# A fused perceiver layer on one core: the softmax behind the loop divided after the mix, and another order there

## The chip, the cores and the metric

The kernel runs on one core of a Trainium2 chip. The metric is the time of one execution on the device in microseconds (us), the median of several runs. The profile is one execution taken by the hardware profiler.

## The reference

The input x is 16 sequences of 64 rows of 512 numbers; the context is 16 sequences of 1601 rows. Three sublayers follow each other, each added to its input after a layer norm:

```python
x = x + xattn(layernorm(x), ctx, ctx)   # q, k, v projections, one head of 512, softmax over the 1601 context rows
x = x + attn(layernorm(x))              # 16 heads of 32, through latent maps, rotation of q and k, causal softmax over 64 rows
x = x + ffn(layernorm(x))               # two ternary-weight linears with 8-bit activations, gelu between, width 2048
```

In `ffn` each row is divided by its absolute maximum, scaled to 127 and rounded before either linear. The rounding is done with an added constant (ROUND), so a pass that scales and adds and a second one that subtracts and clips make up a quantising.

## The kernel before, in words

Two sequences are a pair: 128 rows, one per partition. There are NP = 8 pairs. The loop (L589 on TensorE, L857 on ScalarE, L1234 on VectorE, L258 on SyncE) has eight passes. Pass i does the cross attention of pair i, the self attention of pair k = i - 1 and the feed-forward of pair j = i - 2. Behind the loop stand the self attention of the last pair (k = 7) and the feed-forwards of the last two (ja = 6, jb = 7), and on TensorE also the output product of pair 5 (`f_out_part`, L445), whose hidden half is done in the last pass.

Every engine runs its own list of instructions in the order written; semaphores (`wait_ge`, `then_inc`) join them. Nothing else sets the order.

- In a pass, `score` (L369) makes the 1601 scores of each row, ScalarE exponentiates them, `probs` (L400) turns them, and `values` (L387) multiplies them with 13 blocks of the context. The blocks come through a ring of six slots (`val_ring`), loaded by SyncE (`load_vals`, L213) as slots come free. Each block is four matmul instructions in the trace, two side by side in halves of the array.
- Self attention: `a_turn_x`, `a_latent` (products with the latent weights), `rotate` on VectorE (L1064), `a_turn` (transposes), `a_query`, `a_scores`, then the masks and maxima, the exponentials on ScalarE, the sums and `att_norm` (L1120), which divides the 128x1024 probabilities, then `a_probs` (transposes), copies by `att_out` on ScalarE and on VectorE, `a_mix` (L518, probabilities times values), `mix_out` (copy on ScalarE, L848), `a_out` (output product, L530) and `add_x2` (L1130).
- Behind the loop this softmax runs in two halves of eight heads. The first half has eight small exponentials that also give the sums (L838); the second is one exponential over shifted scores (L930) and a sum on VectorE (`att_sum`, L1116).
- Feed-forward: `norm_x2`, `quant_x2` (L995, L1005), `f_turn`, `f_hidden` (four products), `hidden_out` (VectorE, L1022, reads the bank, scales, adds the bias), `gelu` (ScalarE), `hidden_max`, `hidden_scale` (L1331), scale and round in halves (L1339, L1345), `f_turn_hidden` (L436), copies of the turned halves, and the output product. For the last pair that is `f_out_columns` (L454), by column halves, so that the final add (L1396) and store can start with the first.
- All feed-forwards share the buffer `f_arena`: hidden values in its front, the quantised rows, the quantised hidden values and their transposes (`hq`, `hq_t`) behind.
- `keep_warm` (L355) multiplies the identity by itself n times; each is two instructions in the trace. The results are dropped. Behind the loop it stands six times, 26 products in all.
- GpSimd makes the reciprocal roots of the layer norms (L300) and adds bias rows (L308); SyncE stores results in order (L280 on).

## Time and profile before

| | us |
|---|---|
| median of 3 runs | 559.1 |
| the 3 runs | 562.47, 559.1, 555.76 |
| the profiled execution, own time | 562.07 |
| its span, first to last instruction | 560.2 |
| TensorE busy | 533.7 |
| VectorE busy | 350.0 |
| ScalarE busy | 173.1 |

The profile names the engines PE (TensorE, matmul), PEld (its weight loads), DVE (VectorE), ACT (ScalarE), POOL (GpSimd) and SP (SyncE). A row of the timeline gives the start in us from the span's start, the duration, the engine, the line of the kernel and the operation, what it writes and reads with its shape, how many instructions were merged, and in brackets the idle time ahead of it and what ended it. A line can be that of a helper: L352 is every `product`, L347 every f32 transpose, L777 every ScalarE copy, L357 every keep_warm. Merged rows start with the first and end with the last instruction, and matmul durations hold the drain of the pipeline.

### The profile page before, as it was taken

To read this page: it belongs to the slowest core of one execution; us is meant where nothing else is said; L and a number is where in the kernel's file an instruction comes from. 1 tells how busy PE (TensorE), PEld (TensorE's weight loads), DVE (VectorE), ACT (ScalarE), POOL (GpSimd) and SP (SyncE) were. 2 spreads that over 40 slices of the span, in tenths; PEclk is the share of its full clock that TensorE was granted. 3 is DMA by queue.
4 is the path that set the end of the run, shared out by engine and by line. 5 is a ranking of instruction groups with operands and counts; after the bars stand their busy time and mean duration, and the time that the engine had idled before them with its cause. 6 is when DMAs were issued, how large, how long until landed. Compare 5 with 4: busy or idle time off the path is not lost.

```text
span 560.2 us, 8737 instructions
## 1 busy us (share of the span) xinstructions
PE 533.7 (95%) x3470; PEld 273.7 (49%) x3470; DVE 350.0 (62%) x712; ACT 173.1 (31%) x429; POOL 39.9 (7%) x49
## 2 busy tenths in 40 slices
PE   6999999969999999999999999999999999989986
PEld 3775254517445544536454644545453644444654
DVE  5247963984796267743795268735784379437885
ACT  0142125231144311531245113340253124511533
POOL 0000110000110011000200011001100010001010
PEclk9999999997999999999999999999999999999999
DMA  8999999995547835784666745783668560510001
GB/s 304 421 413 404 345 418 417 412 345 205 197 167 264 323 97 191 250 307 162 235 242 209 293 149 189 262 298 112 220 235 287 202 235 0 191 56 0 22 1 39
DMA packets 30618, 127.70 MB, mean 228 GB/s; under 512 B 3945, under 2 KB 4585, under 8 KB 28913
## 3 DMA queue, kind: packets, MB, share of 16 engines
q1 hardware_dynamic: 29136, 125.91, 60.9%
q10 hardware_dynamic: 1440, 1.22, 0.7%
q8 instruction: 28, 0.46, 0.3%
q14 instruction: 14, 0.11, 0.1%
HBM read 125.02 MB, written 2.10 MB: 227 GB/s over the span
## 4 chain that ended last, share of the span: by engine, by line
PE 71%; DVE 14%; DMA 10%; issue 4%; POOL 1%; ACT 0%; DVEq 0%; POOLq 0%
PE psum L352 27%; PE psum L383 12%; PE psum L396 10%; DMA val_ring<-in_vals 7%; PE psum L347 5%; PE psum L490 5%; DVE small L1034 3%; PE psum L566 3%; DMA key_ring<-in_keys 2%; PE psum L403 2%; DVE f_arena L1046 2%; DVE f_arena L1047 1%; PE psum L526 1%; PE psum L501 1%; PE psum L511 1%
## 5 line engine op out<-in xcount | busy, mean ns | idle before, releaser
L396 PE MATMUL psum<-val_ring,p_t 128*64 128x512 f32 (+1 forms) x416 | 100.1, 610 | 9.7 <-DMA val_ring<-in_vals 9.3
L383 PE MATMUL psum<-key_ring,qk_t 128*64 128x400 f32 (+1 forms) x512 | 92.9, 505 | 0.4 <-DMA key_ring<-in_keys 0.3
L396 PEld LDWEIGHTS psum<-val_ring,p_t 128*64 128x64 f32 (+1 forms) x416 | 26.1, 137 | 73.2 <-issue 42.0
L383 PEld LDWEIGHTS psum<-key_ring,qk_t 128*64 128x64 f32 x512 | 34.1, 136 | 51.0 <-issue 48.9
L352 PE MATMUL psum<-wlat_t,x1n_t 128*128 128x512 f32 x128 | 57.7, 596 | 0.1
L835 ACT ACTIVATE arena_a<-arena_a,small 128x64 f32<-128x64 f32 x112 | 37.2, 333 | 34.0 <-DVE small L1106 34.0
L352 PE MATMUL psum<-w_raw,f_arena 128*128 128x512 fp8e4 x208 | 47.1, 379 | 0.6 <-DVE f_arena L1020 0.6
L300 POOL TENSOR_TENSOR small<-small 128x1 f32<-128x1 f32 x24 | 17.6, 733 | 421.7 <-DVE small L964 421.7
L352 PEld LDWEIGHTS psum<-wlat_t,x1n_t 128*128 128x128 f32 x128 | 23.7, 190 | 26.0 <-issue 25.1
L352 PEld LDWEIGHTS psum<-w_raw,f_arena 128*128 128x128 bf16 x208 | 19.8, 98 | 30.1 <-issue 8.6
L813 ACT ACTIVATE f_arena<-f_arena 128x512 f32<-128x512 f32 x28 | 17.7, 631 | 48.2 <-DVE f_arena L1027 48.2
L777 ACT ACTIVATE x1n_t<-psum 128x512 f32<-128x512 f32 x15 | 8.9, 596 | 73.6 <-PE psum L347 73.6
L352 PE MATMUL psum<-wv_t,scores 128*128 128x512 f32 x64 | 29.6, 605 | 0.7 <-ACT scores L777 0.7
L352 PE MATMUL psum<-xn_t,wqk_fold 128*128 128x128 f32 x256 | 30.2, 276 | 0.0
L352 PEld LDWEIGHTS psum<-xn_t,wqk_fold 128*128 128x128 f32 x256 | 29.6, 193 | 1.1 <-ACT xn_t L777 0.7
L490 PE MATMUL psum<-wlat_t,x1n_t 128*64 128x256 f32 x256 | 29.0, 379 | 0.0
L352 PE MATMUL psum<-wout_t,qf_t 128*128 128x512 f32 x64 | 28.9, 594 | 0.0
L777 ACT ACTIVATE f_arena<-psum 128x1024 bf16<-128x1024 bf16 (+1 forms) x16 | 15.3, 994 | 42.8 <-PE psum L442 35.3
L1027 DVE SCALAR_TENSOR_TENSOR f_arena<-psum,small,b_row 128x512 f32<-128x512 f32 x32 | 23.8, 750 | 4.6 <-PE psum L352 2.3
L1326 DVE TENSOR_TENSOR x<-psum,xb 128x512 f32<-128x512 f32 x8 | 5.5, 692 | 32.6 <-PE psum L352 32.6
L347 PE MATMUL psum<-ident,arena_a 128*128 128x128 f32 x160 | 23.5, 285 | 2.5 <-DVE arena_a L969 1.9
L1062 DVE TENSOR_TENSOR arena_a<-psum,blat_row 128x512 f32<-128x512 f32 x16 | 11.0, 689 | 22.3 <-PE psum L352 22.3
(195 smaller groups left out, 728.2 us busy)
## 6 DMA issues: line engine op xcount, KB each, us to landing
val_ring<-in_vals SPq DMA_DIRECT2D x96, 512.0 KB
key_ring<-in_keys SPq DMA_DIRECT2D x48, 800.0 KB, 6.8
key_ring<-in_keys SPq DMA_DIRECT2D x16, 802.0 KB, 6.5
f_arena<-in_w SPq DMA_DIRECT2D x4, 1024.0 KB, 16.3
val_ring<-in_vals SPq DMA_DIRECT2D x8, 260.0 KB
f_arena<-in_fold SPq DMA_DIRECT2D x4, 512.0 KB, 5.2
x_in<-in_x SPq DMA_DIRECT2D x8, 256.0 KB, 2.6
w_raw<-in_w SPq DMA_DIRECT2D x2, 1024.0 KB, 20.0
```

What stands on the lines that cost most here:

```text
L300: nc.gpsimd.tensor_tensor(col(ln_cols[n] + 9), col(ln_cols[n] + 8), col(half), ALU.pow).then_inc(sem(f"ln{n}_rstd"), 1)
L347: mm = nc.tensor.transpose(bank[:, m * P:(m + 1) * P], src(m), ident[:, :])
L352: mm = nc.tensor.matmul(bank, lhs(n), rhs(n), start=(n == 0), stop=(n == k - 1))
L383: mm = nc.tensor.matmul(bank[b * T:(b + 1) * T, 0:KEYS[c]], qk_t[:, 2 * h + kk, b * T:(b + 1) * T], key_unit(c, h)[:, kk, b, :], start=(h ...
L396: mm = nc.tensor.matmul(banks[0][b * T:(b + 1) * T, :], p_t[0:r, t, b * T:(b + 1) * T], val_ring[0:r, n % VSLOTS, b, :], start=(t == 0), s ...
L490: mm = nc.tensor.matmul(to, x1n_t[:, m, b * T:(b + 1) * T], w[:, :, e, :], start=(m == 0), stop=(m == KC - 1))
L566: mm = nc.tensor.matmul(banks[m], fold_raw[:, k, 0, m * P:(m + 1) * P], fold_raw[:, k, 1, :], start=(k == 0), stop=(k == KC - 1))
L777: return nc.scalar.activation(to, at, ACT.Copy)
L813: nc.scalar.activation(part, part, ACT.Gelu).then_inc(sem("gelu"), 1)
L835: done = nc.scalar.activation(att[:, h, :], att[:, h, :], ACT.Exp, bias=col(a_neg + h), accum_out=col(a_sum + h))
L1027: vec.scalar_tensor_tensor(f.hidden[:, n * D:(n + 1) * D], banks[2 + n], f.col(x_sc), b1_row[:, n * D:(n + 1) * D], ALU.mult, ALU.add).the ...
L1034: last = vec.tensor_reduce(f.col(h_max + n), f.hidden[:, n * D:(n + 1) * D], AX_X, ALU.max, apply_absolute_value=True)
```

## The change

- The last pass of the loop gets an order of its own on TensorE. The sixteen products of pair 5's feed-forward output move from behind the loop in between its context blocks; the transposes of the self attention's probabilities and its mix move ahead of the last two blocks, and a quarter of its output product ahead of the projection. The result of pair 5 moves along on VectorE.
- Behind the loop the softmax of the last pair is cut by pairs of heads instead of first and second eight. Both halves get mask, maximum, shift and one exponential. The probabilities are not divided: they are turned and mixed as they are. A matmul with a block matrix of ones (`a_sums`) gives each row's sum, spread over the 32 columns of its head; `mix_over_sums` takes the reciprocal of that 128x512 bank and multiplies the mix by it, in place of the copy of the mix on ScalarE.
- The last feed-forward works in `key_ring`, which is free by then, and not in `f_arena`. Its hidden values are scaled, rounded, turned and copied in quarters; the third and fourth quarter are scaled on ScalarE. The output product takes four parts.
- For pair 6, both halves are scaled on ScalarE and rounded on VectorE behind the quantising of the last pair's rows. The copy of the turned rows of pair 7 moves from VectorE to ScalarE.
- The order behind the loop changes on all three engines, also the banks; keep_warm stands there once, with 16 products.

The core of the diff. For the two long lists behind the loop on TensorE and ScalarE only the new order is shown, since the old one stands in the kernel above.

```diff
         class Ffn:
             def __init__(self, j):
-                base = f_arena[:, :]
+                base = f_arena[:, :] if j < NP - 1 else key_ring[:, 0:2 * F]
...
+        ones_bd = key_ring[:, 2 * F:2 * F + 2 * HD]
+        att_pairs = att_two.rearrange("p (m e) k -> p e m k", e=2)
+        att_t_pairs = att_t.rearrange("p (m e) q -> p e m q", e=2)
+        att_groups = att.rearrange("p (m g) k -> p g m k", g=GH)
...
-            def f_out_columns(j):
-                f = Ffn(j)
-                for part in range(2):
-                    pe.wait_ge(sem(f"hqt{part}_out"), j + 1)
+            def f_out_columns(j, pair):
+                f = Ffn(j)
+                for part in range(4):
+                    pe.wait_ge(sem(f"quarter{part}_out"), 1)
                     for h in range(2):
                         r = slice(h * D // 2, (h + 1) * D // 2)
-                        for k in range(8 * part, 8 * part + 8):
-                            mm = nc.tensor.matmul(banks[1 + 2 * h][:, r], f.hq_t[:, k, :], w2_t[:, k, r],
+                        for k in range(4 * part, 4 * part + 4):
+                            mm = nc.tensor.matmul(banks[pair[h]][:, r], f.hq_t[:, k, :], w2_t[:, k, r],
                                                   start=(k == 0), stop=(k == F // P - 1))
-                        if part == 1:
+                        if part == 3:
                             mm.then_inc(sem("f_o"), 1)
+
+            def f_turn_quarter(j, n, bank):
+                f = Ffn(j)
+                pe.wait_ge(sem("quarter"), n + 1)
+                to = bank.bitcast(BF16)
+                for k in range(4):
+                    at = (4 * n + k) * P
+                    mm = nc.tensor.transpose(to[:, k * P:(k + 1) * P], f.hq[:, at:at + P], ident_b[:, :])
+                mm.then_inc(sem("quarter_turned"), 1)
...
+            def a_probs_pairs(k, n, bank):
+                pe.wait_ge(sem("a_exp"), k + n + 1)
+                transposes(bank, lambda m: att_two[:, 2 * m + n, :], KC).then_inc(sem("a_pt"), 1)
+
+            def a_sums(k, bank):
+                pe.wait_ge(sem("apt0_out"), k + 1)
+                pe.wait_ge(sem("apt1_out"), k + 1)
+                pe.wait_ge(sem("ones_bd"), 4)
+                for e in range(2):
+                    to = bank[e * T:(e + 1) * T, :].rearrange("p (m q) -> p m q", q=P)
+                    mm = nc.tensor.matmul(to, ones_bd, att_t_pairs[:, e, :, :], start=True, stop=True)
+                mm.then_inc(sem("a_sums"), 1)
...
+                    pe.wait_ge(sem("pt_dve"), 2 * i + 2)
+                    for t in range(5, NT - 2):
+                        f_out_part(j, banks[5], 2 * (t - 5), 2 * (t - 4))
+                        values(i, t, t + 1)
+                    pe.wait_ge(sem("as_out"), k + 1)
+                    a_probs(k, 0, banks[7])
+                    a_probs(k, 1, banks[6])
+                    values(i, NT - 2, NT - 1)
+                    a_mix(k, banks[2])
+                    values(i, NT - 1, NT)
+                    f_out_part(j, banks[5], 2 * (NT - 7), F // P)
+                    turn_y(i)
+                    a_out(k, banks[7], 0, 1)
+                    project(i)
+                    a_out(k, banks[7], 1, KC)
+                    continue
...
+            pe.wait_ge(sem("yn"), NP)
+            a_turn_x(k, banks[4])
+            pe.wait_ge(sem("x1"), NP)
             a_latent(k, 0, banks[6])
             pe.wait_ge(sem("x2"), k)
             a_latent(k, 1, banks[7])
+            a_turn(k, "a_qt", q_lat, banks[3])
+            f_turn(ja, banks[4])
+            pe.wait_ge(sem("qt_out"), k + 1)
+            a_query(k, banks[3])
+            pe.wait_ge(sem("k_out"), k + 1)
+            a_values(k, banks[7], 0, 1)
             pe.wait_ge(sem("q_out"), k + 1)
             a_turn(k, "a_kt", k_lat, banks[6])
+            a_values(k, banks[7], 1, 2)
+            a_scores(k, (0, 1, 2, 3))
+            a_values(k, banks[7], 2, 6)
+            pe.wait_ge(sem("xqt_out"), ja + 1)
+            a_probs_pairs(k, 0, banks[4])
+            a_values(k, banks[7], 6, 8)
+            a_probs_pairs(k, 1, banks[6])
             pe.wait_ge(sem("res"), ja)
+            f_hidden(ja, 0, HB_JA[0])
+            a_sums(k, banks[2])
             pe.wait_ge(sem("v_out"), k + 1)
+            a_mix(k, banks[3])
+            f_hidden(ja, 1, HB_JA[1])
+            f_hidden(ja, 2, HB_JA[2])
+            f_hidden(ja, 3, HB_JA[3])
+            a_out(k, banks[1])
             pe.wait_ge(sem("fh_out"), 4 * ja + 1)
+            keep_warm(16, banks[5][:, 0:P])
+            f_turn(jb, banks[6])
+            f_turn_hidden(ja, 0, banks[5])
             pe.wait_ge(sem("fh_out"), 4 * ja + 4)
             for n in range(4):
+                f_hidden(jb, n, HB_JB[n])
+            f_turn_hidden(ja, 1, banks[0])
             pe.wait_ge(sem("x2"), k + 1)
+            f_out_part(ja, banks[1], 0, F // P)
+            for n in range(4):
+                if n == 3:
+                    pe.wait_ge(sem("fh_out"), 4 * jb + 3)
+                f_turn_quarter(jb, n, banks[QB_JB[n]])
+            f_out_columns(jb, (3, 4))
...
+            def att_exp_pairs(k, n):
                 act.wait_ge(sem("a_max"), k + n + 1)
-                for h in range(8 * n, 8 * n + 8):
-                    done = nc.scalar.activation(att[:, h, :], att[:, h, :], ACT.Exp, bias=col(a_neg + h), accum_out=col(a_sum + h))
-                done.then_inc(sem("a_exp"), 1)
...
+                if i == NP - 1:
+                    mix_out(k)
                 act.wait_ge(sem("yt"), i + 1)
                 copy(y_t.rearrange("p k q -> p (k q)"), banks[4]).then_inc(sem("yt_out"), 1)
-                if k is not None:
+                if k is not None and i < NP - 1:
                     mix_out(k)
...
+            xt_out(k, banks[4])
+            qt_out(k, banks[3])
+            xq_out(ja, banks[4])
+            qf_out(k, banks[3])
+            att_exp_pairs(k, 0)
+            att_exp_pairs(k, 1)
+            att_out_pairs(k, 0, banks[4])
+            att_out_pairs(k, 1, banks[6])
+            for n in range(4):
+                gelu_part(ja, n)
+            hidden_scaled(ja, (0, 1))
+            xq_out(jb, banks[6])
+            hq_out(ja, 0, banks[5])
             gelu(jb)
+            hq_out(ja, 1, banks[0])
             hidden_scaled(jb, (1,))
+            quarter_out(jb, 0, banks[QB_JB[0]])
+            quarter_out(jb, 1, banks[QB_JB[1]])
+            quarter_out(jb, 3, banks[QB_JB[3]])
...
-                if j > 0:
-                    dve.wait_ge(sem("hq"), 2 * j - (j == NP - 1))
+                if 0 < j < NP - 1:
...
+            def att_peak(k, n):
+                if n == 0:
+                    dve.wait_ge(sem("a_s"), k + 1)
+                step(masked((2 * n, 2 * n + 1), (0, 1, 2, 3)))
+                heads = att_pairs[:, n, :, :].rearrange("p m (g k) -> p m g k", k=T)
+                peak = col(a_neg + 8 * n, 8).rearrange("p (m g) -> p m g", g=2)
+                step(vec.tensor_reduce(peak, heads, AX_X, ALU.max, negate=True))
+                shift_by = peak.unsqueeze(3).to_broadcast([P, KC, 2, T])
+                vec.tensor_tensor(heads, heads, shift_by, ALU.add).then_inc(sem("a_max"), 1)
+
+            def mix_over_sums(k, mix, total):
+                dve.wait_ge(sem("a_sums"), 1)
+                step(vec.reciprocal(flat(x1n_t), total))
+                dve.wait_ge(sem("a_y"), k + 1)
+                vec.tensor_tensor(flat(ya_t), mix, flat(x1n_t), ALU.mult).then_inc(sem("ya_out"), 1)
+
...
+                if i == NP - 1:
+                    for g in range(2):
+                        for c in range(2):
+                            vec.memset(ones_bd[g * T:(g + 1) * T, c * HD:(c + 1) * HD], float(g == c)).then_inc(sem("ones_bd"), 1)
...
                     att_norm(k)
+                if i == NP - 1:
+                    att_out(k, banks[6])
                 dve.wait_ge(sem("pv"), NT * (i + 1))
                 dve.wait_ge(sem("c_rec"), i + 1)
                 vec.tensor_scalar(y_n, banks[0], col(e_rec), None, ALU.mult).then_inc(sem("yn"), 1)
-                if k is not None:
+                if i == NP - 1:
+                    result(j, banks[5])
+                elif k is not None:
...
+            def quarter(j, n, scale):
+                f = Ffn(j)
+                r = slice(n * D, (n + 1) * D)
+                if scale:
+                    dve.wait_ge(sem("h_rs"), 2)
+                    step(vec.tensor_scalar(f.hidden[:, r], f.hidden[:, r], f.col(h_rs), ROUND, ALU.mult, ALU.add))
+                else:
+                    dve.wait_ge(sem("h_scaled"), 3)
+                vec.tensor_scalar(f.hq[:, r], f.hidden[:, r], ROUND, QB, ALU.subtract, ALU.min).then_inc(sem("quarter"), 1)
...
-            result(NP - 3, banks[4])
-            masked(k, 0)
-            att_max_half(k, 0)
-            att_max_half(k, 1, shift=True)
-            values_out(k, banks[5])
-            att_norm(k, 0, 8)
-            att_sum(k, 1)
-            att_norm(k, 8, 16)
-            hidden_out(ja, 0)
-            hidden_out(ja, 1)
-            att_out(k, banks[6])
-            hidden_out(ja, 2)
-            hidden_out(ja, 3)
+            att_peak(k, 0)
+            att_peak(k, 1)
+            values_out(k, banks[7])
+            hidden_out(ja, 0, HB_JA[0])
+            mix_over_sums(k, banks[3], banks[2])
+            for n in range(1, 4):
+                hidden_out(ja, n, HB_JA[n])
             hidden_max(ja)
             hidden_scale(ja)
-            hidden_scaled(ja, 0, 1)
-            hidden_round(ja, 0)
             add_x2(k, banks[1])
             norm_x2(jb)
             quant_x2(jb)
-            dve.wait_ge(sem("h_scaled"), 1)
+            hidden_round(ja, 0)
             hidden_round(ja, 1)
-            xq_out(jb, banks[2])
             for n in range(4):
-                hidden_out(jb, n)
+                hidden_out(jb, n, HB_JB[n])
             hidden_max(jb)
             hidden_scale(jb)
-            hidden_scaled(jb, 0, 2)
-            hidden_round(jb, 0)
-            dve.wait_ge(sem("h_scaled"), 2)
-            hidden_round(jb, 1)
-            hq_out(jb, banks[6])
-            result(ja, banks[0])
+            quarter(jb, 0, True)
+            quarter(jb, 1, True)
+            quarter(jb, 2, False)
```

## Rows read from the trace of the kernel before

**Rows 1.** The page's head: span of the profiled execution and its instructions.

```profile
span 560.2 us, 8737 instructions
```

**Rows 2.** Timeline of the last pass: start, us, engine, line, operation, idle before.

```profile
482.20 4.76 PE L396 MATMUL psum<-val_ring,p_t 128*64 128x512 f32 x20
...
490.74 1.22 DVE L1124 TENSOR_TENSOR arena_a<-arena_a,small 128x1024 f32<-128x1024 f32 x1
...
493.20 2.17 PE L396 MATMUL psum<-val_ring,p_t 128*64 128x512 f32 x8 [1.01 <-DMA val_ring<-in_vals]
...
497.26 1.15 PE L526 MATMUL psum<-arena_a,v_bd 128*64 128x64 f32 x32 [0.39 <-DVE arena_a L1128]
...
502.08 0.69 DVE L1326 TENSOR_TENSOR x<-psum,xb 128x512 f32<-128x512 f32 x1 [4.97 <-PE psum L352]
```

**Rows 3.** Timeline behind the loop, 505 to 521 us: from latent products to scores.

```profile
507.12 7.11 PE L352 MATMUL psum<-wlat_t,x1n_t 128*128 128x512 f32 x16
...
516.51 0.69 DVE L1079 TENSOR_TENSOR arena_a<-arena_a 128x512 f32<-128x512 f32 x1
...
517.35 0.63 PE L347 MATMUL psum<-ident,arena_a 128*128 128x128 f32 x4 [0.52 <-DVE arena_a L1079]
...
518.88 0.69 ACT L829 ACTIVATE qf_t<-psum,small 128x512 f32<-128x512 f32 x1 [3.31 <-PE psum L501]
...
519.82 0.90 PE L511 MATMUL psum<-k_bd,qf_t 32*64 32x64 f32 x64
```

**Rows 4.** Timeline behind the loop, 520 to 538 us: from scores to x2.

```profile
520.76 1.42 DVE L1100 SCALAR_TENSOR_TENSOR arena_a<-psum,mask 128x256 f32<-128x256 f32 x4 [0.27 <-PE psum L511]
...
525.60 0.61 ACT L930 ACTIVATE arena_a<-arena_a 128x512 f32<-128x512 f32 x1
...
532.06 2.53 DVE L1034 TENSOR_REDUCE small<-f_arena 128x1 f32<-128x512 f32 x4
...
532.81 3.70 PE L352 MATMUL psum<-wout_t,qf_t 128*128 128x512 f32 x8
...
535.51 0.75 DVE L1343 TENSOR_SCALAR f_arena<-f_arena,small 128x1024 f32<-128x1024 f32 x1
...
536.91 0.68 DVE L1133 TENSOR_TENSOR x_odd<-psum,x_odd 128x512 f32<-128x512 f32 x1
```

**Rows 5.** Groups by line: count, then ns min/median/max, first and last start, forms.

```profile
L1013 DVE RECIPROCAL small<-small 128x1 f32<-128x1 f32 x2 | 0.3, 152 | 0.0
...
L1122 DVE RECIPROCAL small<-small x9: 202/252/254, 123.8 to 527.4; 128x16 f32<-128x16 f32 x7, 128x8 f32<-128x8 f32 x2
...
L1124 DVE TENSOR_TENSOR arena_a<-arena_a,small 128x512 f32<-128x512 f32 x2 | 1.4, 692 | 0.1
```

**Rows 6.** Timeline behind the loop, 536 to 558 us: the last two feed-forwards.

```profile
536.35 1.95 PE L357 MATMUL psum<-ident 128*128 128x128 f32 x16
...
541.56 0.69 DVE L1348 TENSOR_SCALAR f_arena<-f_arena 128x1024 bf16<-128x1024 f32 x1
...
541.79 0.38 PE L426 MATMUL psum<-ident_b,f_arena 128*128 128x128 bf16 x4 [1.21 <-DVE f_arena L1016]
...
542.78 3.61 PE L352 MATMUL psum<-w_raw,f_arena 128*128 128x512 fp8e4 x16 [0.61 <-DVE f_arena L1020]
...
550.48 0.75 DVE L1343 TENSOR_SCALAR f_arena<-f_arena,small 128x1024 f32<-128x1024 f32 x1
...
552.68 1.02 ACT L777 ACTIVATE f_arena<-psum 128x1024 bf16<-128x1024 bf16 x1 [0.90 <-PE psum L442]
...
553.85 3.65 PE L461 MATMUL psum<-w_raw,f_arena 128*128 128x256 fp8e4 x32 [0.53 <-ACT f_arena L777]
```

**Rows 7.** TensorE by stretches: us, busy (instructions), granted clock, DMA share, GB/s.

```profile
122.00:124.00 2.00, 1.08 (x4) 1.00 1.03 223
...
124.00:126.00 2.00, 1.56 (x6) 0.72 1.00 348
...
131.00:132.00 1.00, 1.00 (x8) 0.64 0.49 186
```

More of the change, by code:

```diff
@@ L486, in a_values @@
                     for m in range(KC):
+                        if not first <= KC * b + m < end:
+                            continue
                         w = wlat_t[:, m, 2 * D:3 * D].rearrange("p (m e l) -> p m e l", e=2, l=HD)
@@ L525, in a_mix, with a_out @@
                             at = m * P + b * T
[L526 removed]
+                            mm = nc.tensor.matmul(bank[e * T:(e + 1) * T, at:at + T], v_bd[:, b, two, :, :].rearrange("p e l -> p (e l)"),
                                                   att_t[:, two, b * T:(b + 1) * T], start=True, stop=True)
                 mm.then_inc(sem("a_y"), 1)
[L530 removed]
+            def a_out(k, bank, first=0, end=KC):
                 pe.wait_ge(sem("ya_out"), k + 1)
[L532 removed]
+                for m in range(first, end):
+                    mm = nc.tensor.matmul(bank, ya_t[:, m, :], wout_t[:, m, :], start=(m == 0), stop=(m == KC - 1))
+                if end == KC:
+                    mm.then_inc(sem("a_o"), 1)
             def lat_units(first, end):
@@ L1093, in keys_out, with masked @@
                 vec.tensor_copy(flat(k_t), banks[6]).then_inc(sem("kt_out"), 1)
-            def masked(k, first):
-                heads = att.rearrange("p (m g) k -> p g m k", g=GH)
+            def masked(groups, at_banks):
+                for g in groups:
+                    at = banks[at_banks[g]][:, 0:KC * T].rearrange("p (m k) -> p m k", k=T)
+                    done = vec.scalar_tensor_tensor(att_groups[:, g, :, :], at, ASCALE, per_head(mask[:, :], KC), ALU.mult, ALU.add)
+                return done
@@ L1097, in masked, with att_max @@
+            def att_max(k, at_banks):
                 dve.wait_ge(sem("a_s"), k + 1)
-                for g in range(GH):
-                    at = banks[first + g if g < 2 else 4 + g][:, 0:KC * T].rearrange("p (m k) -> p m k", k=T)
-                    done = vec.scalar_tensor_tensor(heads[:, g, :, :], at, ASCALE, per_head(mask[:, :], KC), ALU.mult, ALU.add)
-                done.then_inc(sem("as_out"), 1)
+                masked(range(GH), at_banks).then_inc(sem("as_out"), 1)
                 dve.wait_ge(sem("as_out"), k + 1)
-            def att_max(k, first):
-                masked(k, first)
```

157 lines of the change are left out of this document (48 added, 109 removed).

## The prediction, made before the changed kernel was run

> **What bounds the kernel now.** I read the page first: the profiled execution has a span of 560.2 us [rows 1]. Its own time was 562.07 us, 1.9 us more than the span; the median of the three runs shown is 559.1, 3.0 us below the profiled run. Differences are worked out on the trace and added to the median. The passes of the loop before the last run the same instructions in both kernels, so only what follows 478 us counts: the last pass and the part behind the loop, some 80 us.
>
> Second came the timeline and the chain of waits of the last pass [rows 2]. The context blocks (four matmuls each) are fed by loads that land late, so TensorE stands still between blocks: 1.01 us at one of them. The pass then goes mix, projection, and the add of x1 at 502.08, which starts the part behind the loop.
>
> Third, that part [rows 3, 4, 6]. It is one dependent chain that hops between engines: latent products, rotation of the keys (VectorE), scores, softmax, mix, output product, then two feed-forwards. TensorE has gaps here that keep_warm products (a product by the identity whose result is dropped) pad. The chain, not any engine's work, sets the end.
>
> **The change, step by step.** One 128x512 f32 pass on VectorE costs 0.69 us [rows 3]; a hand-off to VectorE or ScalarE costs 0.04 (scores end 520.72, mask starts 520.76 [rows 3, 4]) and one back to TensorE 0.15 (517.20 to 517.35 [rows 3]). A TensorE f32 pass of 512 columns paces at 7.11/16 = 0.44 [rows 3], a ternary-weight one at 3.61/16 = 0.23 [rows 6].
>
> *Last pass.* The sixteen products of the third-last feed-forward output come from behind the loop into the gaps between context blocks. A block is two f32 passes side by side, 0.88. From 482.20 three blocks end at 484.84; six pairs of products and a block, 0.45 + 0.88 each, end at 492.8. The probabilities are normalised by 491.96 [rows 2], so their eight transposes follow at once (twice 0.63 [rows 3], overlapping, 1.1, to 493.9), then the copy on VectorE with its hand-offs (to 494.8, one block under it), the mix 1.15 [rows 2], the last block, the last four products 0.9, whose cover is VectorE's scaling of y. That makes 497.7; the turn of y 0.63, a quarter of the output product 0.88 (which hides ScalarE's copy) and the projection 3.70 [rows 4] lead to 503.0, against 502.08. The rows round each drain up; without that I get 0.5 later. I take **+0.7** (0.5 to 0.9). If the last loads land later, because a block releases its ring slot later, they still come before TensorE asks. What leaves the part behind the loop by this is worth nothing there: the products lay under ScalarE's copy, under the rotation and under the copy of the queries.
>
> *Scores.* Before, the key transpose was followed by query product and feed-forward products, and the scores waited for ScalarE's 518.88 to 519.57 [rows 3]. After, the query product runs under the key rotation, and the keys are last: 0.15 + 0.63 + 0.04 + 0.69 + 0.15 + 0.90 = 2.56 from the end of the rotation to the end of the scores, where it was 520.72 - 517.20 = 3.52. **-1.0.** The result of the third-last feed-forward also leaves VectorE here, where it only filled a wait; its store goes out earlier on SP's queue, and nothing there waits behind it but the other stores.
>
> *Softmax to x2.* Before, from the end of the scores (520.72) to the add of x2 (536.91) it took 16.2 us [rows 3, 4]. After, from the same zero: half the masks 0.71, maximum 0.69, shift 0.69, so 2.15 with steps; the second half 4.25; its exponential 0.61 [rows 4], 4.9; hand-off and four transposes 0.63, 5.7; ScalarE's copy 0.61, 6.35; the product with ones, sized as a context block, 7.4. Eight small exponentials, two sums and two scalings are gone. In their place stands **a reciprocal of 128x512**, which no row of before has. The nearest rows [rows 5]: 153 ns for 1 element per partition, 202 for 8, 252 for 16, so 6.3 to 7.0 ns an element, while a multiply (692 ns for 512, 1224 for 1024) takes 1.04. The slope carried to 512 gives 202 + 504 x 6.3 = 3.4, or 3.75 by the steeper one. I take **3.5**, at 10.95; lower bound 0.7, if it ran like a multiply. The multiply ends at 11.7. In VectorE's queue behind it stand three biased evictions of the hidden values (0.7 each, 13.85), for which ScalarE's gelus wait, then the four maxima 2.53 (16.4), the scale 0.9 [rows 4], and the add of x2, at 17.3. The output product, 11.7 + 0.15 + 3.7 = 15.6, is ready first. **+1.1** (with the lower bound, 9.35 for the multiply, TensorE's hidden products set the evictions and it is -0.75; with 3.75, +1.3).
>
> The Trainium skill ("VectorE: DVE Perf Modes", First, the fixed hardware budget) says that the reciprocal is an iterative divide with a repeat count of 8. At that page's 0.96 GHz this would be an estimated 8.3 ns an element, 4.4 us here, and the sum 0.9 more; the trace's 6.3 to 7.0 agrees in kind and is the price I use.
>
> *Second-last to last feed-forward.* Normalising and quantising x2 are as before. From then to the first hidden product it was 1.13 (541.79 less a hand-off, to 542.78 [rows 6]). Now TensorE first turns the hidden half, which waits for a rounding of 0.69 [rows 6] that VectorE does behind the quantising: 0.69 + 0.14 + 0.63 = 1.46, longer than the other branch (turn 0.38, copy 0.61 on ScalarE, hand-offs 0.2). **+0.35.** The own buffers remove waits on the shared one, but the copied halves they waited for were early anyway.
>
> *Quarters.* Before, 550.48 (scale) to 553.85 (output product) took 3.37, with a ScalarE copy of 1.02 in it [rows 6]. Now VectorE does two quarters of scale and round (about half of 0.75 and 0.69 plus a fixed 0.1 each, 0.9 a quarter) and two roundings (0.43 each): 2.65, then a turn and hand-offs, 0.55; TensorE works through its queue in order, so no column product starts ahead of the last turn. The smaller copies are hidden under that. **-0.05**, and the 3.65 us of products stay.
>
> Sum: 0.7 - 1.0 + 1.1 + 0.35 - 0.05 = **+1.1 us**, 560.2 on the median. The memsets for the matrix of ones fall into VectorE's wait for the scores and cost nothing.
>
> **Rivals.** *The clock falls.* The padding is one batch now, 16 products of two instructions (sixteen instructions took 1.95 [rows 6]), 3.9 us behind the output product: 15.6 + 3.9 = 19.5 from the scores. The quantised x2 comes 17.3 + 4.75 = 22.0 after them (536.91 to 541.65 before). So TensorE idles 2.5 us, works 0.38, idles 0.35; before, it idled 1.21 [rows 6]. In this trace the clock fell once: TensorE was busy 1.08 of 2 us, then the granted clock went to 0.5 (1.2 GHz), for 6.8 us in all: a first row of 0.72, three of 0.50, a last of 0.64 [rows 7]. Against: the tail of before, idle for 1.2 and 0.6 us there, kept 1.00. A fall would halve the 3.61 us of hidden products wholly or in part: 2 to 3.6, say 3. Time 559.1 + 1.1 + 3 = 563.2. The Trainium skill ("TensorE: Matmul & The Clock Gate", Rules for kernel authors) names idle gaps between bursts of matmuls as what drops the clock.
>
> *It stays low to the end* (the other side). If the clock is still or again low in the output columns, whose turns are small and waited for, these 3.65 double as well: 1.1 + 3.6 + 3.65 = 8.3, 567.4. It decides from where the low stretch reaches past some 555 us; 6.8 us from 542 don't reach so far.
>
> *The division is cheap.* Reciprocal at 0.7: 0.7 - 1.0 - 0.75 + 0.35 - 0.05 = -0.75, 558.4. Against it stand three sizes on one line in rows 5.
>
> *The filled gaps shorten the pass*, so that x1 is earlier, not later. The 1.01 us wait is the most there is, since the blocks' order behind the normalising stays: 558.5. For it speaks only that work moved into waiting time.
>
> **How the numbers follow.** No fall and +1.1: 0.50. Fall: 0.32. Low to the end: 0.06. Cheap division: 0.06. Shorter pass or something unseen: 0.06. The likeliest is 560.2 (its own range 558.7 to 561.5). The cases without the 0.06 at 567.4 span 558.4 to 564; the three runs of before lie 6.7 us apart, so the median itself moves by a microsecond or two: 556.5 to 565. A measurement of this kernel can tell about 1% from no change, 5.6 us. Only the low clock to the end passes that by itself, a single fall does with an unlucky median: slower 0.12. Faster by 5.6 has no mechanism here, only what I overlooked: 0.06. Within 1%: 0.82.
>
> **What would show it.** The add of x1 0.5 to 0.9 later, with no load wait between the blocks; rotation to scores 1 us shorter; one 128x512 reciprocal of 3.4 to 3.8 us and the x2 add 17.3 after the scores; TensorE idle near 2.5 us before the last hidden products with the granted clock at 1.00; 3.3 us from scale to output columns. A reciprocal under 1 us, or a granted clock of 0.5 behind 540 us, would make it wrong.

## The result, and the profile after

Median of 20 runs each: 561.12 us with the change, 558.57 before; ratio 1.0045 (95% interval 1.0025 to 1.0066), 2.5 us more (1.4 to 3.7). The forecast was 560.2, +1.1. The direction and "within 1%" held. Of the terms of the sum, one was too small by 1.3 us and three came out 0.25 to 0.5 us lower than forecast, which cancelled in part.

The kernel after in the profiler: own time 560.08, span 558.0 [rows 1 give 560.2 before]. The two spans can't be compared directly: before's profile holds the fall of the clock at 124 us [rows 7], and after's holds none. So I measure from the first masks of the last pass, when VectorE adds the mask to the scores, and from mark to mark (each is the start of the instruction named, but for the end of the key rotation and the end of the last add):

| stretch, us | before | step predicted | after | change |
|---|---|---|---|---|
| first masks of the last pass to add of x1 | 19.77 | +0.7 | 21.80 | +2.03 |
| x1 to end of the key rotation | 15.12 | 0 | 15.12 | 0 |
| rotation to first masks behind the loop | 3.56 | -1.0 | 2.59 | -0.97 |
| first masks to add of x2 | 16.15 | +1.1 | 16.85 | +0.70 |
| x2 to last hidden products | 5.87 | +0.35 | 5.97 | +0.10 |
| hidden products to scale | 7.70 | 0 | 7.70 | 0 |
| scale to output columns | 3.37 | -0.05 | 2.84 | -0.53 |
| output columns to the end of the last add | 4.17 | 0 | 4.21 | +0.04 |
| sum | 75.71 | +1.1 | 77.08 | +1.37 |

The last pass, TensorE's timeline of the kernel after (start, us, engine, line, operation, idle before), answers [rows 2]:

```profile
478.54 2.80 PE L402 MATMUL psum<-val_ring,p_t 128*64 128x512 f32 x12
481.27 0.60 PE L456 MATMUL psum<-w_raw,f_arena 128*128 128x512 fp8e4 x2
481.81 1.08 PE L402 MATMUL psum<-val_ring,p_t 128*64 128x512 f32 x4
482.82 0.60 PE L456 MATMUL psum<-w_raw,f_arena 128*128 128x512 fp8e4 x2
...
490.55 1.09 PE L353 MATMUL psum<-ident,arena_a 128*128 128x128 f32 x8
```

No row of the stretch has a bracket: TensorE waits for no load any more. But the six pairs of products and block start 1.547 us apart (9.28 us from 481.27 to 490.55), where I had 1.33.

The softmax, VectorE's timeline of the kernel after, answers [rows 4]:

```profile
518.16 0.76 DVE L1147 SCALAR_TENSOR_TENSOR arena_a<-psum,mask 128x256 f32<-128x256 f32 x2 [1.09 <-PE psum L529]
...
525.77 3.36 DVE L1168 RECIPROCAL x1n_t<-psum 128x512 f32<-128x512 f32 x1 [0.27 <-PE psum L546]
529.16 0.69 DVE L1170 TENSOR_TENSOR qf_t<-psum,x1n_t 128x512 f32<-128x512 f32 x1
529.77 2.06 DVE L1076 SCALAR_TENSOR_TENSOR f_arena<-psum,small,b_row 128x512 f32<-128x512 f32 x3
531.75 2.45 DVE L1083 TENSOR_REDUCE small<-f_arena 128x1 f32<-128x512 f32 x4
...
535.01 0.69 DVE L1184 TENSOR_TENSOR x_odd<-psum,x_odd 128x512 f32<-128x512 f32 x1
```

One reciprocal of 3.36 us is the longest instruction of this stretch; the multiply ends 11.69 us after the first mask (529.85 - 518.16). Behind it VectorE has no gap up to x2, which the output product (529.91 to 533.61 in the next fence) doesn't delay.

The end, TensorE's timeline of the kernel after, answers [rows 6]:

```profile
529.91 3.70 PE L564 MATMUL psum<-wout_t,qf_t 128*128 128x512 f32 x8 [0.56 <-DVE qf_t L1170]
533.45 3.73 PE L363 MATMUL psum<-ident 128*128 128x128 f32 x32
539.81 0.40 PE L432 MATMUL psum<-ident_b,key_ring 128*128 128x128 bf16 x4 [2.63 <-DVE key_ring L1065]
...
540.98 3.61 PE L358 MATMUL psum<-w_raw,key_ring 128*128 128x512 fp8e4 x16
```

TensorE idles 2.63 us ahead of the last hidden products (2.5 predicted). The products still take 3.61 us, the duration at a granted clock of 1.00.

### The profile page after: what moved, and what is told of

Same layout as the page of the kernel before. It is cut to its first block, busy times and chain, and to the rows that moved or that the text cites. A ratio compares the mean times of both kernels' runs of the same rounds, so it can differ in the third digit from the quotient of the medians.

```text
span 558.0 us, 8692 instructions
## 1 busy us (share of the span) xinstructions
PE 530.5 (95%) x3454; PEld 268.6 (48%) x3454; DVE 351.5 (63%) x714; ACT 173.8 (31%) x418; POOL 39.9 (7%) x49
## 4 chain that ended last, share of the span: by engine, by line
PE 72%; DVE 13%; DMA 13%; issue 1%; SPq 1%; ACT 1%; POOL 0%; DVEq 0%; ACTq 0%
PE psum L358 23%; PE psum L389 11%; PE psum L402 11%; DMA val_ring<-in_vals 7%; PE psum L353 5%; PE psum L507 4%; PE psum L564 4%; DVE small L1083 3%; DMA b_row<-in_w 3%; PE psum L600 3%; DMA key_ring<-in_keys 2%; PE psum L409 2%; DVE f_arena L1095 2%; DVE f_arena L1096 2%; PE psum L557 1%; DVE f_arena L1076 1%
## 5 line engine op out<-in xcount | busy, mean ns | idle before, releaser
L402 PE MATMUL psum<-val_ring,p_t 128*64 128x512 f32 (+1 forms) x416 | 98.9, 603 | 6.6 <-DMA val_ring<-in_vals 6.4
L358 PE MATMUL psum<-w_raw,f_arena 128*128 128x512 fp8e4 x192 | 43.6, 379 | 0.0
L358 PEld LDWEIGHTS psum<-w_raw,f_arena 128*128 128x128 bf16 x192 | 18.3, 98 | 27.2 <-issue 7.5
L850 ACT ACTIVATE f_arena<-f_arena 128x512 f32<-128x512 f32 x24 | 15.1, 631 | 42.6 <-DVE f_arena L1076 42.6
L353 PEld LDWEIGHTS psum<-ident,arena_a 128*128 128x128 f32 x160 | 17.4, 141 | 15.1 <-issue 13.8
L1188 DVE TENSOR_SCALAR_CACHE_REDUCE scores<-psum 128x400 f32<-128x400 f32 (+1 forms) x32 | 18.3, 571 | 9.9 <-PE psum L389 9.9
## 6 DMA issues: line engine op xcount, KB each, us to landing
w_raw<-in_w SPq DMA_DIRECT2D x2, 1024.0 KB, 20.1
```

The source lines that it names most:

```text
L353: mm = nc.tensor.transpose(bank[:, m * P:(m + 1) * P], src(m), ident[:, :])
L358: mm = nc.tensor.matmul(bank, lhs(n), rhs(n), start=(n == 0), stop=(n == k - 1))
L402: mm = nc.tensor.matmul(banks[0][b * T:(b + 1) * T, :], p_t[0:r, t, b * T:(b + 1) * T], val_ring[0:r, n % VSLOTS, b, :], start=(t == 0), s ...
L850: nc.scalar.activation(part, part, ACT.Gelu).then_inc(sem("gelu"), 1)
L1188: vec.tensor_scalar(scores[:, KOFF[c]:KOFF[c] + KEYS[c]], banks[c % 2][:, 0:KEYS[c]], 1.0, None, ALU.mult, ALU.max, accum_out=col(m_grp + ...
```

## The experiments

Ratios are against the kernel before, run on the same chip beside each; after's own is 1.0045. Stretches are those of the table, each from one profile.

**The division.** A copy of the same bank in place of the reciprocal; this leaves the division out.

```diff
-                step(vec.reciprocal(flat(x1n_t), total))
+                step(vec.tensor_copy(flat(x1n_t), total))
```

> The changed kernel with a VectorE copy of the 128x512 sums in place of their reciprocal, so the mix is multiplied by the sums and not divided by them. Theory A (the reciprocal stands in VectorE's queue ahead of the hidden values and is on the path): the 3.36 us become 0.69, the add of x2 comes 1.8 us sooner (15.1 after the scores instead of 16.9), the kernel 1.8 us faster than the changed one, about 559.3 on the median. Theory B (the reciprocal lies under TensorE's hidden products and gelus): less than 0.5 us sooner.

558.25 us, ratio 1.0012 (0.9982 to 1.0042). The masks to x2 took 15.15 us, 1.70 less than after. VectorE's timeline of this kernel:

```profile
524.98 0.69 DVE L1168 COPY x1n_t<-psum 128x512 f32<-128x512 f32 x1 [0.27 <-PE psum L546]
525.98 0.69 DVE L1170 TENSOR_TENSOR qf_t<-psum,x1n_t 128x512 f32<-128x512 f32 x1 [0.31 <-PE psum L557]
526.87 2.48 DVE L1076 SCALAR_TENSOR_TENSOR f_arena<-psum,small,b_row 128x512 f32<-128x512 f32 x3 [0.20 <-PE psum L358]
...
532.52 0.69 DVE L1184 TENSOR_TENSOR x_odd<-psum,x_odd 128x512 f32<-128x512 f32 x1
```

The instruction is 2.67 us shorter, but only 1.70 us of it arrives at x2: the multiply now waits for the mix (0.31), and the three evictions wait for the hidden products (0.20 ahead of them, and 2.48 instead of 2.06 for the three). TensorE is next in line, as the forecast's lower bound had it.

**The switches in the pass.** Twelve of the sixteen products in one group instead of six pairs, the rest of the order kept.

```diff
-                    for t in range(5, NT - 2):
-                        f_out_part(j, banks[5], 2 * (t - 5), 2 * (t - 4))
-                        values(i, t, t + 1)
+                    values(i, 5, 6)
+                    f_out_part(j, banks[5], 0, 2 * (NT - 7))
+                    values(i, 6, NT - 2)
```

> The changed kernel, in the last pass the twelve products of pair 5 in one group behind the first of the six context blocks instead of two ahead of each. Theory A (each change between a context block and the products costs TensorE some 0.25 us, and that made x1 late): from the first mask of the last pass to the add of x1 20.6 us instead of 21.8, the kernel 1.2 us faster than the changed one. Theory B (loads set the pace of the blocks): 21.8 or more, since ring slots come free later.

558.54 us, ratio 1.0011 (0.9989 to 1.0033). Masks to x1: 20.52, 1.28 less than after. TensorE's timeline of this kernel:

```profile
481.75 2.76 PE L456 MATMUL psum<-w_raw,f_arena 128*128 128x512 fp8e4 x12
484.44 4.51 PE L402 MATMUL psum<-val_ring,p_t 128*64 128x512 f32 x20
488.88 1.09 PE L353 MATMUL psum<-ident,arena_a 128*128 128x128 f32 x8
```

Twelve products take 2.69 us (481.75 to 484.44), 0.22 each, and five blocks 4.44, 0.89 each: these are the durations that I had used. Alternating, two products and a block took 1.547 us instead of 1.34. Five fewer changes to products and back give 1.28 us, some 0.25 each.

The starts of single matmuls in the trace of the kernel after add up to the same. Inside a block the second two halves start 0.43 us after the first, and a product starts 0.22 after a product. From a block to a product it is 0.53 (480.74 to 481.27), from a product to a block 0.31 (481.50 to 481.81), and the second halves of that block come after 0.48 (482.29): 0.10 + 0.09 + 0.05. The weight loads take part in it (the weight loads' timeline of the kernel after, then of this one; the bracket is idle time of the load path):

```profile
482.81 0.11 PEld L456 LDWEIGHTS psum<-w_raw,f_arena 128*128 128x128 bf16 x2 [0.81 <-issue]
483.35 0.20 PEld L402 LDWEIGHTS psum<-val_ring,p_t 128*64 128x64 f32 x4 [0.42 <-issue]
```

```profile
481.74 2.27 PEld L456 LDWEIGHTS psum<-w_raw,f_arena 128*128 128x128 bf16 x12 [0.81 <-issue]
484.44 0.20 PEld L402 LDWEIGHTS psum<-val_ring,p_t 128*64 128x64 f32 x4 [0.42 <-issue]
```

At each change the first load of the new kind starts together with its matmul (482.81 beside 482.82); between the halves of one block it starts 0.43 us ahead (479.88 for the matmul at 480.31). The Trainium skill ("TensorEngine Tiling (Array Packing)", Tiling Modes) says that changing the mode of the array drains TensorE. The blocks work in two column halves (128\*64 in the rows), the products in the whole array (128\*128); the trace agrees, with some 0.25 us for there and back. The two kinds also differ in data type, but that isn't needed for the loss: the transposes at 490.55 are f32 like the blocks and use the whole array, and they start 0.52 us after the block's last halves; the next block starts 0.20 after the last transpose, where one transpose follows another by 0.11.

**The order of before in the last pass**, the rest as after: products in pieces behind the loop, the result of pair 5 behind the first `att_peak`, one piece of the value products behind the scores.

```diff
-                if i == NP - 1:
-                    ...
-                    continue
...
+            f_out_part(NP - 3, banks[5], 0, 3)
...
+            f_out_part(NP - 3, banks[5], 10, F // P)
...
             att_peak(k, 0)
+            result(NP - 3, banks[5])
```

> The changed kernel with the order of the last pass as before, the sixteen products of pair 5 behind the loop again, in the waits of the key rotation. Theory A (the last pass lost 2.0 us by the interleaving and its order): mask to x1 19.8 us, rotation to scores still about 2.6, the kernel 1.8 to 2.0 us faster than the changed one, about 559. Theory B (what the pass loses the part behind the loop gains, since the products must go somewhere): no difference beyond 0.5 us.

557.82 us, ratio 1.0001 (0.9980 to 1.0021). Masks to x1: 19.08, 2.72 less than after. It gave some back: rotation to masks 2.75 (2.59 in after), and masks to x2 17.50 (16.85), since the result (515.57 below, between the first half of the softmax and the masks of the second) stands in VectorE's queue where the chain runs. VectorE's timeline of this kernel:

```profile
515.57 0.74 DVE L1092 SCALAR_TENSOR_TENSOR k_bd<-psum,small,k_bd 128x512 f32<-128x512 f32 x1
516.23 0.74 DVE L1133 SCALAR_TENSOR_TENSOR arena_a<-psum,mask 128x256 f32<-128x256 f32 x2
```

**How often does the order of before wait?** The kernel before, unchanged: once with ten executions, as a control, then twice with a single one, for the pass alone.

> The kernel before, unchanged, as one more kernel beside its own runs: a ratio of 1.000 within its interval if the stretch ahead of the last pass takes the same time in every copy of a kernel; away from 1 by up to 0.4% if a copy by itself (where its data lie) shifts the loading stage, as the 476.5 to 478.9 us of the first mask in the others may mean. From the mask to the end 75.7 us, and no fall of the clock at the latent products.

> The kernel before, unchanged, looked at again for one number: the time from the first mask of the last pass to the add of x1. It was 19.77 us in the first profile of this kernel, 19.08 with the same order in e3_pass_before and 21.86 in e9_before_again. Theory A (the order of before usually waits little for loads, and the new order with its fixed 21.80 loses some 2 us): 19 to 20.3. Rival B (the loads usually land late in the order of before, and the new order loses next to nothing): 21 to 22.

> The same kernel and the same question once more, since the loads differ from one execution to the next. Theory A: 19 to 20.3 us from the first mask of the last pass to the add of x1. Rival B: 21 to 22.

The control gave 557.75 against 557.46, ratio 0.9998 (0.9975 to 1.0021). The single executions gave 557.33 and 558.72 us. Masks to x1: 21.86, 20.16 and 19.71, beside 19.77 in the first profile. From the masks to the end of the last add the control took 79.46 us, not the 75.7 expected: 2.09 of that is this pass, and 1.68 a fall of the clock at the hidden products (below). TensorE's timelines of the control and of the second single execution:

```profile
484.20 1.08 PE L396 MATMUL psum<-val_ring,p_t 128*64 128x512 f32 x4 [1.53 <-DMA val_ring<-in_vals]
...
487.57 1.08 PE L396 MATMUL psum<-val_ring,p_t 128*64 128x512 f32 x4 [1.07 <-DMA val_ring<-in_vals]
489.72 1.94 PE L396 MATMUL psum<-val_ring,p_t 128*64 128x512 f32 x8 [1.07 <-DMA val_ring<-in_vals]
```

```profile
484.98 1.08 PE L396 MATMUL psum<-val_ring,p_t 128*64 128x512 f32 x4 [1.34 <-DMA val_ring<-in_vals]
486.25 1.08 PE L396 MATMUL psum<-val_ring,p_t 128*64 128x512 f32 x4 [0.20 <-DMA val_ring<-in_vals]
488.47 1.94 PE L396 MATMUL psum<-val_ring,p_t 128*64 128x512 f32 x8 [1.14 <-DMA val_ring<-in_vals]
```

Before's pass is set by the landing of the loads, which differs from one execution to the next; the order of after took 21.80 or 21.81 in all seven profiles that have it, set by TensorE. Against the mean of before's four (20.4) the new order costs 1.4 us, not 2.03 (20.1 and 1.7 with the 19.08 of the run above). It is as long as the worst of them. The two single executions fall to theory A; the control shows that what B says happens too.

**The softmax of before** with after's pass, query and key order and quarters: halves of eight heads, probabilities divided (`att_norm`), the mix copied by ScalarE, eight keep_warm products among it, and pair 6's hidden products in other places on TensorE.

```diff
-            att_peak(k, 0)
-            att_peak(k, 1)
+            dve.wait_ge(sem("a_s"), k + 1)
+            masked(range(GH), (0, 1, 2, 3)).then_inc(sem("as_out"), 1)
...
+            att_norm(k, 0, 8)
+            att_sum(k, 1)
+            att_norm(k, 8, 16)
...
-            mix_over_sums(k, banks[3], banks[2])
```

> The changed kernel with the softmax of before behind the loop: eight small exponentials, one large, sums, scaling of the probabilities on VectorE and a copy of the mix on ScalarE, no product of ones. Theory A (the division on the mix costs more than it saves): scores to the add of x2 about 14.9 us instead of 16.9, the kernel 2 us faster than the changed one. Theory B (VectorE's queue is full either way): 16.5 to 17, no difference.

557.86 us, ratio 0.9980 (0.9957 to 1.0003). Masks to x2: 15.24, 1.61 less than after, and 0.91 less than before. VectorE's timeline of this kernel:

```profile
523.37 0.20 DVE L1188 RECIPROCAL small<-small 128x8 f32<-128x8 f32 x1 [0.23 <-ACT arena_a L904]
523.61 0.69 DVE L1190 TENSOR_TENSOR arena_a<-arena_a,small 128x512 f32<-128x512 f32 x1
524.22 0.68 DVE L1202 TENSOR_REDUCE small<-arena_a 128x8 f32<-128x512 f32 x1
...
533.62 0.69 DVE L1211 TENSOR_TENSOR x_odd<-psum,x_odd 128x512 f32<-128x512 f32 x1 [1.07 <-PE psum L564]
```

A reciprocal of 8 and a multiply of 512 for either half, 1.78 us together, and one sum of 0.68 stand where the reciprocal and the multiply of the spread bank take 4.05. Here the scaling and rounding of pair 6's hidden rows are gone from VectorE's queue ahead of x2 (in before they stand there [rows 4], 535.51 to 536.91), so VectorE waits 1.07 us for the output product.

**The padding and the clock.** Without the keep_warm products ahead of the last hidden products; with 26 instead of 16; and after itself beside them.

```diff
-            keep_warm(16, banks[5][:, 0:P])
+            keep_warm(26, banks[5][:, 0:P])
```

> The changed kernel without its 16 keep_warm products behind the loop, so that TensorE idles some 6.4 us instead of 2.6 ahead of the last feed-forward. Theory A (a long idle stretch lowers the clock): a granted clock of 0.5 behind that stretch in the profile, the last hidden products up to 3.6 us longer, the kernel 2 to 4 us slower than the changed one. Theory B (idle time alone doesn't matter here): clock 1.00, no difference.

> The changed kernel with 26 keep_warm products instead of 16, so that TensorE idles some 1.4 us instead of 2.6 ahead of the last feed-forward. Theory A (the 2.6 us lower the clock in a part of the executions, and that is what the median has above the 1.4 us of the trace): no fall behind 520 us, more executions at a mean clock of 1.0, the median about 1 us below that of the changed kernel. Theory B (the falls come from the loading stage, in both kernels alike): no difference.

> The changed kernel once more on the same chip as the others, to see how far its segments repeat: from the last pass's mask to the end 77.1 us where the clock doesn't fall in it, the median 2 to 3 us above before.

Without: 561.82 us, 1.0068 (1.0038 to 1.0097). With 26: 559.39, 1.0033 (1.0006 to 1.0061). After itself: 560.34, 1.0047 (1.0016 to 1.0078). So leaving the padding out costs 1.5 us in the medians, where theory A had 2 to 4, and more of it gains the 1 us of theory A; but the intervals overlap in both cases. TensorE's timelines, first without, then with 26:

```profile
540.97 0.59 PE L432 MATMUL psum<-ident_b,key_ring 128*128 128x128 bf16 x4 [6.29 <-DVE key_ring L1064]
...
542.34 5.70 PE L358 MATMUL psum<-w_raw,key_ring 128*128 128x512 fp8e4 x16
```

```profile
539.94 0.40 PE L432 MATMUL psum<-ident_b,key_ring 128*128 128x128 bf16 x4 [0.40 <-DVE key_ring L1065]
...
541.12 3.61 PE L358 MATMUL psum<-w_raw,key_ring 128*128 128x512 fp8e4 x16
```

After 6.29 us idle the granted clock is at its lower level (1.2 GHz: 0.50 from 541 to 546 us in the windows) and the products take 5.70 us. All ten executions without padding had a mean clock of 0.994 or less; where the clock fell is known of the profiled one alone. More padding than 16 is not told apart from 16 in time. The control of before shows that the fall was not a rival of the change alone. TensorE's timeline of the control:

```profile
538.08 0.38 PE L426 MATMUL psum<-ident_b,f_arena 128*128 128x128 bf16 x4 [1.20 <-DVE f_arena L1016]
539.07 5.30 PE L352 MATMUL psum<-w_raw,f_arena 128*128 128x512 fp8e4 x16 [0.61 <-DVE f_arena L1020]
```

The idle times are those of [rows 6], there with 3.61 us of products, here with 5.30 and a granted clock of 0.50 from 540 to 543 us. The clock fell here in two of before's four profiles. With the change's 16 products it fell here in two of eight: in two of the five whose idle time was 2.62 or 2.63 us, and in none of the three where it was 1.26 to 1.76.

**The gap at the latents.** In after, no products are left around the turn of x1, and TensorE now idles 1.09 us ahead of it and 0.78 between it and the latent products. In the second profile of after, TensorE's timeline shows it:

```profile
504.14 0.63 PE L353 MATMUL psum<-ident,arena_a 128*128 128x128 f32 x4 [1.09 <-DVE arena_a L1018]
505.55 8.80 PE L358 MATMUL psum<-wlat_t,x1n_t 128*128 128x512 f32 x16 [0.78 <-ACT x1n_t L814]
```

The latent products took 8.80 us instead of 7.10, with a granted clock of 0.50 from 507 to 509 us. So keep_warm products were put there:

```diff
+            pe.wait_ge(sem("x1"), NP)
+            keep_warm(4, banks[1][:, 0:P])
             a_turn_x(k, banks[4])
-            pe.wait_ge(sem("x1"), NP)
+            keep_warm(2, banks[1][:, 0:P])
```

> The changed kernel with keep_warm products around the turn of the last normalised x1: four ahead of it and two behind it, where the kernel before had the rest of an output product and three products of pair 5, and where TensorE now idles 1.09 and 0.78 us. Theory A (these idle times let the clock fall in a part of the executions, 1.7 us each time, because the moved products had been padding there): latent products at 7.1 us and the granted clock at 1.00 from 500 to 515 us, the median 0.5 to 1 us below that of the changed kernel. Theory B (falls at that place are chance and as frequent before): no difference, or falls as before. The segments from mask to x1 (21.8) and from scores to x2 (16.9) stay.

560.42 us, ratio 1.0050 (1.0023 to 1.0077): no gain. The latent products took 7.13, but in this profile the clock fell at the hidden products (5.16 us). Over all profiles the latent products met a fall in three of seven without anything in the gap, and in none of seven with something there. That points at the gap but doesn't show it, and the time says that covering it alone is worth nothing that this measurement sees.

**The better halves together.** The softmax of before; the pass order of before, with twelve products in one group behind block 7 and four behind the loop; the result ahead of the wait for the scores; the query and key order, quarters and own buffers of after.

```diff
+                    values(i, 5, 7)
+                    f_out_part(j, banks[5], 0, 12)
+                    values(i, 7, NT)
...
+            f_out_part(NP - 3, banks[5], 12, 15)
+            f_out_part(NP - 3, banks[5], 15, F // P)
...
+            result(NP - 3, banks[5])
             dve.wait_ge(sem("a_s"), k + 1)
```

> The changed kernel with the softmax of before behind the loop and the last pass in the order of before, but twelve products of pair 5 in one group behind the seventh context block (the loads of the last two blocks are issued by then) and four behind the loop. If the losses are the interleaving and the division on the mix, and the gains the order of queries and keys, the quarters and the scaling of pair 6 behind x2: mask to x1 19.8 us, scores to x2 15.2, the stretch from the mask to the end 73 us against 75.7 of before and 77.1 of the changed kernel, so some 2.5 us faster than before, 556. If they are not: no faster than before.

554.66 us, ratio 0.9950 (0.9920 to 0.9979): faster than either kernel. Masks to x1 20.09 (19.8 expected), rotation to masks 2.59, masks to x2 15.22 (15.2 expected), scale to columns 2.85; the sum is 73.74 against 77.08 for after and 75.71 for before.

## Why the prediction was right, and where its terms were off

*Last pass: +0.7 predicted, +2.03 in the first pair of traces.* This term was mis-sized. Its mechanism (no load wait left, x1 later) was right, and the durations of product and block too, but the sum joined them without a price for going from one to the other: 6 x (1.547 - 1.33) = 1.3 us, which is all of the miss. The one-group run takes 1.28 of that back. There was a second mistake, of the other sign. I took one profile's load waits for before's. In four profiles its stretch was 19.71 to 21.86, so the change costs about 1.4 us on average there. The rival of a shorter pass was priced too low as well: 1.01 us was the longest wait for a load, but the five in the pass of that profile sum to 1.93, and those of the control to 4.11.

*Scores: -1.0 predicted, -0.97 found.* The query product lay under the key rotation as worked out.

*Softmax to x2: +1.1 predicted, +0.70 found.* The reciprocal took 3.36 us where 3.4 to 3.75 was extrapolated and 3.5 taken; the multiply ended 11.69 us after the first mask, 11.7 predicted. What was too long is the queue behind it: the forecast went from 11.7 to 17.3, 5.6 us, and the trace took 5.16, since instructions on VectorE that don't wait for each other start some 0.08 us before the last one's end (three evictions in 2.06, four maxima in 2.45). The rival of a cheap division is refuted: taking the division away gives 1.70. With after's pass, quarters and query and key order kept, the old softmax is 1.61 us shorter than the new. It is also 0.91 shorter than in before, and what the trace shows moved there is pair 6's scaling and rounding, out of VectorE's queue ahead of x2 (not tried by itself).

*The Trainium skill's divide* ("VectorE: DVE Perf Modes", First, the fixed hardware budget), from which I estimated 8.3 ns an element: the trace has 3.36 us for 512, 6.6 ns. It fits an iterated divide in that the operation takes far longer than a multiply (0.69 us for the same 512), but not that estimate's size, and the measurement decides.

*Second-last to last feed-forward: +0.35 predicted, +0.10 found.* The rounding ran as the next instruction without a gap and the turn's 0.62 overlaps the products: 1.23 us from the quantising to the first product, 1.46 worked out.

*Quarters: -0.05 predicted, -0.53 found.* Mis-sized too, and added wrongly: its terms, 2.65 and 0.55, make 3.20 and so -0.17. In the trace three roundings in a row started 0.34 us apart rather than 0.43, which with the rest made 2.48 rather than 2.65, and the columns began 0.36 us after the last of them rather than 0.55. VectorE's timeline of the kernel after, then TensorE's:

```profile
550.06 1.10 DVE L1406 TENSOR_SCALAR key_ring<-key_ring 128x512 bf16<-128x512 f32 x3
```

```profile
551.52 3.66 PE L467 MATMUL psum<-w_raw,key_ring 128*128 128x256 fp8e4 x32
```

*The rival of the clock (0.32, 563.2).* Idle before the hidden products was 2.63 us (2.5 worked out), and the fall that it feared cost 1.3 to 1.7 us of products where it came (4.87 to 5.30 against 3.61), not 3. What I had wrong is the comparison: I held it against a tail of before that kept 1.00 in one profile, and that tail falls too. I also looked at the hidden products alone: in the second profile of after the clock fell at the latent products, around which some of the moved products had stood. I had put their leaving at nothing; that it caused the fall isn't shown. The Trainium skill's rule on idle gaps ("TensorE: Matmul & The Clock Gate", in the section Why this matters for your kernels, which the prediction names otherwise) fits the profile without padding, 6.29 us idle; at 1.2 us idle the kernel before did either. The low clock to the end was not seen in any profile.

*The sum.* Trace +1.37, and +1.1 forecast: that these lie so close is luck, since the miss of +1.33 in the pass met misses of -0.40, -0.25 and -0.48. The runs have +2.5 (1.4 to 3.7). With before's mean pass the trace gives only some +0.8. Two small pieces lie outside the table. From the output columns to the end of the span, behind the last add, it is 6.48 and 6.51 us in after's two profiles and 6.30 to 6.39 in before's four, some 0.1 more than the table has. The time of an execution beyond its span is 2.02 us on average in after (30) and 1.81 in before (87), 0.2 more.

The rest, over 1 us, is open. Falls of the clock are not it: executions with a mean clock of 1.00 took 559.7 us on average in after (9 of 30) and 556.3 in before (31 of 87), 3.4 apart. From the first masks of the third pass to those of the last, five passes that run the same instructions, it was 304.7 us on average in six profiles with before's last pass order (303.7 to 305.4) and 305.6 in eight with after's, the one-group order among them (304.6 to 306.8). That would cover most of it, but the ranges overlap and no cause is seen.

Open, too, is why the two kernels with the old softmax in the new order kept the clock at 1.00 so often (8 of 10, and 9 of 12 in the best). Part of their standing in time comes from that: among executions at 1.00 the best is 1.8 us ahead of before beside it (554.6 against 556.3 on average), and the one with after's pass is not ahead but 1.3 behind (557.1 against 555.8).

## What to carry to other kernels

Cost a filler by what it does to its neighbours: small products between blocks of another array shape paid 0.25 us for each change there and back, and one group of twelve paid it once. A wait for loads differs from execution to execution, so ask several profiles before work is put into it. Divide where the divisor is small: the reciprocals of 16 sums a row and the multiplies over all 1024 probabilities took 1.8 us, the reciprocal over the spread bank alone 3.4.

## What the runs showed of the hardware

- A reciprocal of 128x512 f32 out of PSUM took 3.36 us, a copy of the same bank 0.69.
- A change from two-column-half f32 blocks to whole-array products and back cost some 0.25 us: 0.10 into the products, 0.09 out of them, 0.05 inside the next block. f32 transposes in the whole array met the same 0.09 to 0.10 at either side, so a change of data type isn't needed for it.
- One unchanged pass that waits for loads took 19.71, 19.77, 20.16 and 21.86 us in four profiles.
- The granted clock fell for some 3.4 us at idle times of 1.2 and 0.6 us in two of four profiles of one unchanged kernel, and each fall cost 1.7 us there. After 6.29 us idle it fell in the one profile taken, and none of ten executions kept a mean clock above 0.994.
